# Attention start-up reordered around its key weights; FFN input tiles transposed by DMA instead of TensorE

**Trace summary.** The page is one execution under the profiler, slowest core; times in us unless marked ns, Lnnn a source line. Parts: engine busy times, 40 slices in busy tenths (PEclk is TensorE's granted clock), DMA queues, the critical chain, the costliest instruction groups (busy, mean ns, idle before and its releaser), DMA issues.

```text
span 3138.9 us, 55053 instructions; the slowest of 8 cores (3094.6 to 3138.9 us)
## 1 busy us (share of the span) xinstructions
PE 2989.1 (95%) x18822; PEld 1403.9 (45%) x18822; DVE 1470.7 (47%) x2276; ACT 1695.6 (54%) x2001; POOL 727.5 (23%) x850
## 2 busy tenths in 40 slices
PE   4999999998999999899999999899999989999999
PEld 2444444443444444444444444455454544444444
DVE  4736666666646666543222221556665533222222
ACT  4449999973189999863222222345545533222222
POOL 5500000004310000214134111223323423332111
PEclk9999999999999999999999999999999999999999
DMA  9300001133010101445525313321122453433111
GB/s 186 66 1 2 28 29 42 55 104 109 1 28 1 42 28 48 102 121 128 108 72 113 85 54 82 100 73 70 68 68 75 91 128 86 108 81 81 54 61 48
DMA packets 79017, 221.76 MB, mean 71 GB/s; under 512 B 13152, under 2 KB 17312, under 8 KB 78368
## 3 DMA queue, kind: packets, MB, share of 16 engines
q1 hardware_dynamic: 53824, 163.13, 15.7%
q0 software_dynamic: 24928, 55.11, 10.9%
HBM read 204.06 MB, written 69.21 MB: 87 GB/s over the span
## 4 chain that ended last, share of the span: by engine, by line
PE 76%; ACT 8%; DVE 5%; issue 5%; POOL 2%; DMA 2%; another core or an unknown queue 1%; ACTq 0%; DVEq 0%; SPq 0%; POOLq 0%
PE wide L1089 14%; PE wide L1110 14%; PE bank L964 11%; ACT e_sb L1685 7%; PE bank L1138 7%; PE wide L949 6%; PE wide L1159 6%; PE bank L1262 4%; PE bank L891 3%; PE bank L993 3%; PE bank L1015 3%; PE bank L789 2%; PE wide L843 1%; PE bank L1159 1%
## 5 line engine op out<-in xcount | busy, mean ns | idle before, releaser
L1685 ACT ACTIVATE e_sb<-wide 128x1024 bf16<-128x1024 f32 x1024 | 964.1, 1044 | 22.7 <-remote 8.6
L964 PE MATMUL bank<-e_sb,v_sb 64*128 64x512 bf16 x4072 | 684.5, 378 | 5.1 <-remote 4.4
L1089 PE MATMUL wide<-f_xnT,w1s 128*128 128x512 bf16 x2048 | 449.3, 381 | 5.8 <-ACT h_sb L1691 5.8
L1110 PE MATMUL wide<-h_sb,w2s 128*128 128x512 bf16 x2048 | 452.6, 379 | 0.0
L949 PE MATMUL wide<-ring,k_sb 64*128 64x512 bf16 x2048 | 429.4, 380 | 15.1 <-ACT e_sb L1685 6.0
L1691 ACT ACTIVATE h_sb<-wide,b1f 128x512 bf16<-128x512 f32 x256 | 175.5, 687 | 480.5 <-PE wide L1089 480.5
L964 PEld LDWEIGHTS bank<-e_sb,v_sb 64*128 64x128 bf16 x4072 | 239.4, 93 | 225.7 <-issue 120.3
L475 POOL TENSOR_TENSOR rt<-raw,cos_t 128x512 bf16<-128x512 bf16 x128 | 147.0, 1153 | 771.5 <-DVE raw L1430 727.5
L1089 PEld LDWEIGHTS wide<-f_xnT,w1s 128*128 128x128 bf16 x2048 | 200.8, 98 | 249.3 <-issue 10.5
L1110 PEld LDWEIGHTS wide<-h_sb,w2s 128*128 128x128 bf16 x2048 | 198.6, 98 | 229.9
L993 PE MATMUL bank<-ring,a_wq 64*128 64x512 bf16 x768 | 267.3, 378 | 0.0
(11 more groups left out here) (254 smaller groups left out, 3639.3 us busy)
## 6 DMA issues: line engine op xcount, KB each, us to landing
f_xt<-xs SPq DMA_DIRECT2D x64, 512.0 KB, 4.1
a_xt<-xin SPq DMA_DIRECT2D x48, 512.0 KB
xs<-f_xt SPq DMA_DIRECT2D x32, 512.0 KB
b_xt<-xs SPq DMA_DIRECT2D x32, 512.0 KB, 3.7
xs<-b_xt SPq DMA_DIRECT2D x32, 512.0 KB
yout<-f_xt SPq DMA_DIRECT2D x32, 512.0 KB
xs<-a_xt SPq DMA_DIRECT2D x28, 512.0 KB
a_xe<-xin SPq DMA_DIRECT2D x16, 512.0 KB, 9.1
```

Source lines behind the costliest of these rows:

```text
L964: ins = t.matmul(half[4 + hh], v_sb[r, kc, hp, hh * 64:hh * 64 + 128], e_of[i % 5][r, hh * 512:(hh + 1) * 512], start=(kc == 0 and rg == t ...
L1089: ins = t.matmul(half[fc % 2], f.w1[s][:, c, fc * 128:(fc + 1) * 128], f.xnT[G % 2][:, c, :], start=(c == 0), stop=(c == NCH - 1))
L1110: ins = t.matmul(half[2 + jc % 2], f.w2[s][fc // 8][:, fc % 8, jc * 128:(jc + 1) * 128], f.h[:, fc, :], start=(fc == 0), stop=(fc == NFC - 1))
L1685: a.activation(e_of[i % 5], wide[i % 2][:].rearrange("p a b -> p (a b)"), AF.Exp, scale=INV_SCALE_A).then_inc(sm["ex"], N("ex", (s, i)))
```

**Old kernel.**

| what | value |
|---|---|
| time | 3140.99 us, median of 3 (3134.54 to 3420.55) |
| profiled execution: time, span of its slowest core | 3140.53 us, 3138.9 us |
| TensorE busy | 2989.1 us (95%) |
| ScalarE, VectorE, GpSimd busy | 1695.6 (54%), 1470.7 (47%), 727.5 us (23%) |
| DMA, mean | 71 GB/s; 0.85 of the engines' time in 0 to 47 us, 0.39 in 1432 to 1992 us (an FFN) |
| key, query, value, output weights: median from issue to landing | 14.8, 32.6, 57.8, 77.7 us |
| LayerNorm of the first tile starts, PSUM copy of the fourth ends | 25.40 us, 39.3 us |
| load of a 512 KB tile of x in the FFNs, issue to landing | 4.1 us |

**Reference program.**

```python
x = x + attn_a(ln(x))   # 16 heads, rotary on q and k, softmax(q k / 32) v, Wo
x = x + ffn(ln(x))      # router on the last token picks 1 of 8 experts per sequence
x = x + attn_b(ln(x))   # causal linear attention, buckets of 64, Wo and bias
x = x + ffn(ln(x))
# ffn: hidden + 0.3 * ((gelu(hidden @ w1[sel] + b1) @ w2[sel] + b2) @ Wo + bo)
```

**Modification.** Four things are done. The key weights are issued first, then the constants in the order of their use, and the query, value and output weights each at the end of a group of eight key chunks; the copy of the key weights to DRAM moves behind the loads of x. The first sequence's normalised tiles alternate between two buffers. The products and copies that spread the rotation tables run behind key chunks 0, 2, 4 and 6, and the table arithmetic on VectorE is split around the first four tiles' statistics. In both FFNs the tiles 4 to 31 are no longer flipped by TensorE and copied by VectorE: SyncE issues a transposing DMA from the normalised tile into the group's buffer, four of them in a row for a group, and the first hidden product of a group waits for all four.

The diff, cut to its core (semaphores, `dve_tables`' split and moves of the remaining constants left out):

```diff
@@ -215,7 +216,10 @@
-    pos = put(48, "t_pos", [128, 512])
+    a_xn2 = put(184, "a_xn2", [128, D], BF16)
+    xn_of = [a_xn, a_xn2]
+
+    pos = put(100, "t_pos", [128, 512])
     ang = sb("t_ang", [128, 512])
@@ -355,13 +359,36 @@
     def pool_init(g):
+        load_w(g, 0, "wk", w_k, dr["aWkT"])
         g.memset(ident[:], 0.0).then_inc(sm["const"], N("const"))
+        g.memset(mhalf[:], -0.5)
+        g.memset(one1[:], 1.0).then_inc(sm["const"], N("const"))
+        for b in range(NG):
+            g.wait_ge(sm["const"], last("const"))
+            g.memset(poff[32 * b:32 * b + 32, :], float(512 * b)).then_inc(sm["const"], N("const"))
+        g.wait_ge(sm["const"], last("const"))
+        f3 = frow[:].rearrange("p (b i) -> p b i", b=NG)
+        for i in range(32):
+            ins = g.memset(f3[:, :, i], float(np.float32(10000.0 ** (-i / 32.0))))
+        ins.then_inc(sm["const"], N("const"))
+        g.wait_ge(sm["const"], last("const"))
+        g.iota(pos[:], pattern=[[1, 512]], base=0, channel_multiplier=0, allow_small_or_imprecise_dtypes=True)
+        g.wait_ge(sm["const"], last("const"))
+        g.affine_select(out=ident[:], in_=ident[:], compare_op=ALU.not_equal, fill=1.0, base=0,
+                        pattern=[[-1, 128]], channel_multiplier=1).then_inc(sm["const"], N("const", "first"))
         g.memset(psw[:], 0.0).then_inc(sm["const"], N("const"))
...
         g.wait_ge(sm["const"], last("const"))
-        g.affine_select(out=ident[:], in_=ident[:], compare_op=ALU.not_equal,
-                        fill=1.0, base=0, pattern=[[-1, 128]], channel_multiplier=1)
+        for b in range(NG):
+            for k in range(2):
+                for two in range(2):
+                    s4 = sels[:, k, b, :].rearrange("p (h i two) -> p h i two", h=2, two=2)[:, :, :, two]
+                    g.affine_select(out=s4, in_=s4, compare_op=ALU.not_equal,
+                                    fill=-1.0 if (k, two) == (1, 0) else 1.0, base=-32 * b,
+                                    pattern=[[0, 2], [-1, 32]], channel_multiplier=1)
+        for tt in range(4):
+            pool_rstd(g, (0, 0, tt))
@@ -419,17 +425,12 @@
     def pool_attn_a(g, n):
-        load_w(g, n, "wk", w_k, dr["aWkT"])
-        load_w(g, n, "wq", w_q, dr["aWqT"])
-        load_w(g, n, "wv", w_v, dr["aWvT"])
-        load_w(g, n, "wo", w_o, dr["aWoT"])
         for s in range(NSEQ):
...
                 g.wait_ge(sm["nrm"], V("nrm", (s - 1, NG * NCH - 1)))
-            g.dma_start(bv_bc[:], dr["abv"][0:1, :].partition_broadcast(128)).then_inc(sm["bv"], N("bv", (n, s), 16))
-            if s == 0:
-                for tt in range(4):
-                    pool_rstd(g, (n, s, tt))
+            if s > 0:
+                g.dma_start(bv_bc[:], dr["abv"][0:1, :].partition_broadcast(128)
+                            ).then_inc(sm["bv"], N("bv", (n, s), 16))
             for g_ in range(NG):
@@ -437,9 +438,20 @@
                         pool_rstd(g, (n, s, tiles.pop(0)))
+                    if s == 0 and c == 0:
+                        g.wait_ge(sm["sin"], V("sin", 2 * g_))
                     pool_cos(g, "kev", (s, "k", g_, c), c, g_)
...
                         pool_rstd(g, (n, s, tt))
+                    if s == 0 and c == 7:
+                        if g_ == 0:
+                            load_w(g, n, "wq", w_q, dr["aWqT"])
+                        elif g_ == 1:
+                            load_w(g, n, "wv", w_v, dr["aWvT"])
+                            g.dma_start(bv_bc[:], dr["abv"][0:1, :].partition_broadcast(128)
+                                        ).then_inc(sm["bv"], N("bv", (n, s), 16))
+                        elif g_ == 2:
+                            load_w(g, n, "wo", w_o, dr["aWoT"])
                 if s == 1 and g_ == 1:
@@ -447,7 +459,7 @@
                 g.wait_ge(sm["wks"], V("wks", n))
-            g.memset(v_sb[:, 0:6, :, 64:128], 1.0).then_inc(sm["ones"], N("ones", s))
+            g.memset(v_sb[:, 0:6 if s else NT, :, 64:128], 1.0).then_inc(sm["ones"], N("ones", s))
             if s == 1:
@@ -657,10 +669,9 @@
             load_kv(sy, 0, t)
-            if t == 8:
-                for hf in range(2):
-                    sy.wait_ge(sm[f"wk{hf}"], V(f"wk{hf}", n))
-                sy.dma_start(wks[:], w_k[:]).then_inc(sm["wks"], N("wks", n, 16))
+        for hf in range(2):
+            sy.wait_ge(sm[f"wk{hf}"], V(f"wk{hf}", n))
+        sy.dma_start(wks[:], w_k[:]).then_inc(sm["wks"], N("wks", n, 16))
         for s in range(NSEQ):
@@ -722,6 +733,13 @@
+    def flip_x(sy, n, k):
+
+        f = F_[n]
+        sy.wait_ge(sm["lna"], V("lna", (n, k)))
+        sy.dma_start_transpose(f.xnT[k // 4 % 2][:, :, k % 4 * 128:(k % 4 + 1) * 128], f.xn[:, k % 2, :]
+                               ).then_inc(sm[f"xt{k % 4}"], N(f"xt{k % 4}", (n, k), 16))
+
     def f_ld(k):
@@ -737,12 +755,17 @@
         load_router(sy, n, 1)
+        for k in range(4, 8):
+            flip_x(sy, n, k)
         for k in range(nk):
...
                 load_x(sy, n, (n, k + 8), f_ld(k + 8), f.xt[:, k % 8, :], (k + 8) // NT, (k + 8) % NT)
+            if k % 4 == 3:
+                for kk in range(k + 5, min(k + 9, nk)):
+                    flip_x(sy, n, kk)
             if k == nk - 5 and n == 1:
@@ -854,14 +877,16 @@
-    def pe_tables(t):
-
-        t.wait_ge(sm["tab"], V("tab", "cos"))
-        t.wait_ge(sm["sin"], V("sin", "sin"))
-        for i in range(2 * NG):
-            if i > 1:
+    def pe_tables(t, b):
+
+        if b == 0:
+            t.wait_ge(sm["const"], V("const", "all"))
+            t.wait_ge(sm["tab"], V("tab", "cos"))
+            t.wait_ge(sm["sin"], V("sin", "sin"))
+        for i in (2 * b, 2 * b + 1):
+            if b > 0:
                 t.wait_ge(sm["sin"], V("sin", i - 2))
-            t.matmul(half[4 + i % 2], sels[:, i % 2, i // 2, :], tcs[:, i % 2, :], start=True, stop=True
+            t.matmul(half[4 + i % 2], sels[:, i % 2, b, :], tcs[:, i % 2, :], start=True, stop=True
                      ).then_inc(sm["frq"], N("frq", i))
@@ -915,6 +939,8 @@
                 pe_chunk(t, n, s, "k", g_, c, w_k, "wr" if s else "wk")
+                if s == 0 and g_ == 0 and c % 2 == 0:
+                    pe_tables(t, c // 2)
                 if (g_, c) != (0, 0):
@@ -1079,8 +1099,11 @@
                 t.wait_ge(sm["vcp"], V("vcp", (2, NSEQ * NT - 1, 1)))
+            elif G == 0:
+                t.wait_ge(sm["trd"], V("trd", (n, 3)))
             else:
-                t.wait_ge(sm["trd"], V("trd", (n, G * 4 + 3)))
+                for k in range(G * 4, G * 4 + 4):
+                    t.wait_ge(sm[f"xt{k % 4}"], V(f"xt{k % 4}", (n, k)))
         if fc > 1 or G > 0:
@@ -1114,14 +1137,8 @@
                     pe_router(t, n, 1, jc // 2, 4)
-                flips = (3, 4, 6, 7) if G == 0 else (1, 3, 5, 7)
-                if jc in flips and G + 1 < 2 * NG:
-                    if G == 0 and jc == 3:
-
-                        t.wait_ge(sm["res"], V("res", (0, 1, NT - 1, 1) if n == 1 else (2, NSEQ * NT - 1, 1)))
-                    f_flip(t, n, (G + 1) * 4 + flips.index(jc))
             if G == 2 * NG - 1 and n == 1:
-                t.wait_ge(sm["trd"], V("trd", (n, 8 * NG - 2)))
+                t.wait_ge(sm["res"], V("res", (0, 1, NT - 1, 1)))
                 b_flip(t, 2, 0)
@@ -1264,7 +1281,7 @@
     def pe_program(t):
-        t.wait_ge(sm["const"], V("const", "all"))
+        t.wait_ge(sm["const"], V("const", "first"))
         t.matmul(half[0][:, 0:1], frow[:], one1[0:1, :], start=True, stop=True).then_inc(sm["frq"], N("frq", "col"))
@@ -1373,9 +1392,10 @@
         if s == 0:
+            dve_tables(v, 0)
             for tt in range(4):
                 dve_kv_stats(v, s, tt)
-            dve_tables(v)
+            dve_tables(v, 1)
         else:
@@ -1388,8 +1408,8 @@
                     dve_kv_stats(v, s, tt)
-                if s == 0 and g_ == 0 and c == 0:
-                    v.wait_ge(sm["sin"], V("sin", 2 * NG - 1))
+                if s == 0 and c == 0:
+                    v.wait_ge(sm["sin"], V("sin", 2 * g_ + 1))
                 dve_rotate(v, (s, "k", g_, c), "pmm", 2 + c % 2, k_sb[:, c, sl])
@@ -1519,12 +1534,10 @@
                                 ).then_inc(sm["prep"], N("prep", (n, k)))
-            if G + 1 < 2 * NG:
+            if G == 1:
                 for tl in range(4):
-                    if G == 1:
-                        dve_router(v, n, 1, tl, 4)
-                    flip_out((G + 1) * 4 + tl)
-            elif n == 1:
+                    dve_router(v, n, 1, tl, 4)
+            if G + 1 == 2 * NG and n == 1:
                 for j in range(2):
@@ -1614,14 +1627,16 @@
-    def act_tables(a):
+    def act_sines(a):
         a.wait_ge(sm["tab"], V("tab", "ang"))
...
         a.activation(tcs[:, 1, :], ang[:], AF.Sin).then_inc(sm["sin"], N("sin", "sin"))
-        for i in range(2 * NG):
-            b, dst = i // 2, (cos_t, sin_t)[i % 2]
+
+    def act_tables(a, b):
```

(36 more changed lines are left out.)

**After the run.** Faster: a run takes 1.2% less time than it did.

The change is faster by 1.24%: ratio of the times 0.9876, 95% interval 0.9846 to 0.9906; the medians of all 20 executions of each are 3164.86 us before and 3116.03 us after. On 3141 us the ratio is worth 39 us (30 to 48 us by the interval); 43 had been forecast.

A forecast was written before the change was run, and what follows sets the result against it. Bound by TensorE nearly everywhere, busy for 95% of the span. 3141 us less 19 at the start and 24 in the FFNs gives 3098 us, 8 times in 10 between 3083 and 3128 us.

The forecast's parts named there:

- 19 at the start: Start: net gain of about 19 us, from the first key chunk running earlier.
- 24 in the FFNs: Both FFNs: 56 flipped tiles at 0.44 us, 24.6 us on TensorE's path, less 1 us for late tiles.
- First key chunk at 28 us: Start: first key chunk at 28 us instead of 47.13 us, 19 us gained.
- Key weights landed at 20 to 25 us: Start: key weights, issued first, should land at 20 to 25 us.
- The load of x of 17.41 us: Key chunks: three unneeded weights slow it; half of 11.2 us idle may go, tables and weight issues return 4 to 5.
- 0.44 us for a flipped tile, 12.3 us for an FFN: FFNs: each flipped tile displaces the next weight product by 0.44 us; 28 tiles in each of two FFNs, 24.6 us.
- 1 us for late tiles: FFNs: allowance of 1 us lost where transposed tiles land late.
- The slack of 24 us: FFN groups: about 24 us between normalising the last tile and needing it, against 4.1 us for a plain 512 KB load.
- The way to the other side, transposes over 18 us a tile: FFNs: slow transposing DMA makes each of 14 group starts wait 10 us, giving 3240 us; slower by over 2% 0.07.

The follow-up runs named there:

- the start part alone: Changed kernel with its FFN part undone (flips by TensorE, copies by VectorE as before); ratio 0.9943 (0.9876 to 1.0009) against the kernel before.
- the FFN part alone: Kernel before plus only the transposing DMA for tiles 4 to 31 of both FFNs; ratio 0.9895 (0.9779 to 1.001).

**Why the prediction was right, and which terms were not.**

The forecast was 3098 us from 3141, a gain of 43 us: 19 at the start and 24 in the FFNs. Measured was 1.24%, 39 us (34.5 us of span on the four cores whose stages are compared). **The main cause stands: TensorE's path lost about 17 us of waiting before the first score product, and 19 us in the FFNs because 448 transposes (56 tiles of eight) no longer run on TensorE.** With the start part alone the first score product came 16.8 us earlier and the FFNs kept their 582 and 591 us; with the FFN part alone the FFNs lost 5.4 and 12.6 us and the start stayed at 46.9 us.

- **First key chunk at 28 us: right** (27.57 on the slowest core, 46.92 before), though in part by luck, since two terms offset each other. It was said that the first normalisation begins near 17 us and that two buffers shorten each of four rounds of normalising, transposing and copying from 3.4 to 2.4 us. It began at 14.47 us (25.40 before), 2.5 us earlier than said, which is 10.9 us of the gain. The four rounds took 12.8 us against 13.9, only 1.1 us less where 1 us each had been said: the statistics now wait 1.3 to 2.3 us for each tile of x, the last of which took 16.0 us to land beside the key weights (9.0 before), and the fourth round waits 1.95 us for the scale that GpSimd computes for it. With one buffer put back alone the first chunk came 0.5 us later in the mean and the first score product at the same 183.9 us. The rest is the rotation tables: 7.6 us lay between the last copy and the first chunk, 0.3 us do now. Together 10.9 + 1.1 + 7.3 = 19.3 us.
- **Key weights landed at 20 to 25 us: wrong, at little cost.** Their halves landed at 18.1 and 30.3 us, and TensorE stood for 1.04 us for the second.
- **The load of x of 17.41 us: the step was that three unneeded weights made it slow, that half of the 11.2 us in which TensorE idled may go, and that the tables pay this back. Its net of nothing was nearly right, its reasons not.** That wait lay on the chain, but TensorE idled only 3.3 us for it, since it had seven more chunks to run meanwhile. And the weights were only part of what made it slow: in the kernel before, loads of x beside the weights took 8.5 to 9.2 us, and 15.3 to 17.9 us only while the key weights were copied to DRAM as well. VectorE waited 3.2 us for the load, less than the copy added to it, and the change moves the copy behind these loads; that alone was not run. With the three weights issued together at 23 us, VectorE waited for no load of x behind the first chunk and the first score product came 0.6 us later: spreading them was not what gained. Idle time fell by 2.7 us, and TensorE's busy time rose by 5 us, with the tables, eight flips more and products at a lower rate at the beginning. So from the first chunk to the first score product the kernel takes 155.7 us where it took 153.6, and 2 us of the 18.7 are given back. The pace of most chunks is set by a round of 5.55 us for two chunks through VectorE and GpSimd, the same before and after.
- **0.44 us for a flipped tile, 12.3 us for an FFN: right.** The second FFN went from 591.2 to 578.7 us, 12.5 us. The copies on VectorE and the waits for them were off the path, as forecast: the 28 tiles gained what their displacement gives, 28 x 0.44 = 12.3 us, and no more.
- **"1 us for late tiles": this is the mis-sized term.** The slack of 24 us between a group's last normalisation and its first product was nearly real (22.1 us in most groups, of which the landings left 4.2 us at least), but it was the wrong place to look. In group 0 of the first FFN the wait came earlier, at the two-deep buffer of normalised tiles: SyncE issues in order and sat for 18.32 us on a small router load in front of its first transpose, ScalarE stood 8.81 us for the buffer, ahead of a copy that frees PSUM, and TensorE 4.65 us; then 16 products took 5.68 instead of 3.6 us. The first FFN gained 6.9 us instead of 12.3. The trace of the kernel before had this load, with 15.82 us to issue. In the second FFN it held SyncE as long (19.61 us on core 0), but began 7.7 us before the products by w2, and TensorE waited at most 0.6 us on cores 0 to 3. With the transposes issued ahead of the router's loads the first FFN gained 11.0 us; TensorE still waited 1.0 us there (mean of the four cores), behind two transposes that took 10.7 to 13.0 us to land (cores 0 and 1) beside the load of the FFN's output weights.
- **The way to the other side, transposes over 18 us a tile, did not come:** issue 1.22 us and landing 3.1 us in the median. The Trainium skill, "VectorE: DVE Perf Modes", section "The three transpose paths", gives 1309 ns for a 128x128 bf16 block by the DMA; eight in a row would be 10.5 us for a tile, an estimate by that page. The trace is well below it with 3.1 us for the whole tile in the median, and above it, on cores 0 to 3, only in two tiles each (14.0 to 20.8 us). The same skill's "TensorE: Matmul & The Clock Gate", Part 4 (PE-mode transpose), has about 275 ns for one transpose inside a kernel; by that an FFN would have gained 62 us (28 x 8 x 0.275, an estimate), where the displacement measured here is 0.44 / 8 = 0.055 us each.

What stays open: why the issue of one small load takes 18 us. It was seen while the FFN's output weights were loading and behind two other router loads, which landed 25 us after their issue; with the transposes put ahead one of them took 6.7 us to issue there, against 1.22 us in the median; neither taking the weights' load away nor moving those two loads was tried.

**What to carry to other kernels.**

Price work that moves off a saturated engine by what it displaces there (the next product started 0.44 us later), and not by its own busy rows. Work that moves to a DMA takes a place in the order of the queue that issues it: look at what that queue issues just before, and at every buffer that now waits for a landing, the shallowest first. A long DMA wait on the chain of waits is worth only what the bounding engine idled for it: 17.41 us there were 3.3 us here. Before a slow transfer is put down to one neighbour, compare it with transfers of its kind that had the same neighbour and were fast.

**What the hardware showed unexpectedly.**

- One transposing DMA of a 128x1024 bf16 tile adds 59132 / 56 = 1056 packets under 512 B (the kernel with the FFN part alone has as many packets). It lands in 3.1 us in the median, took 11.3 to 11.9 us beside the load of the FFN's output weights, and 14.0 to 20.8 us beside the loads of attention b's weights (cores 0 to 3 of the changed kernel).
- A small DMA can hold the issuing queue for long: the same router load took 18.32 us to issue while the FFN's output weights were loading, and 0.78 us when it came behind the transposes and these weights had landed.
- Beside a 2 MB copy from SBUF to DRAM, 512 KB loads of x took 15.3 to 17.9 us; beside weight loads without that copy, 8.5 to 9.2 us.
- An idle stretch of 4.65 us on TensorE was followed by 5.3 us at a mean granted clock of 0.60, part of it at the lower of the two levels (1.2 GHz): products started 0.43 us apart instead of 0.22. The wait cost 4.65 us, and 2.1 us more behind it.
